# The last step of a gated graph network, taken one graph at a time, with the second last result shared by ScalarE and GpSimd

**Trace summary.** The page is one execution under the profiler, slowest core; times in us unless marked ns, Lnnn a source line. Parts: engine busy times, 40 slices in busy tenths (PEclk is TensorE's granted clock), DMA queues, the critical chain, the costliest instruction groups (busy, mean ns, idle before and its releaser), DMA issues.

```text
span 403.2 us, 6712 instructions
## 1 busy us (share of the span) xinstructions
PE 394.0 (98%) x2155; PEld 213.4 (53%) x2155; DVE 343.6 (85%) x638; ACT 305.9 (76%) x491; POOL 272.7 (68%) x245
## 2 busy tenths in 40 slices
PE   7899999999999999999999999999999999999994
PEld 6445555555555555555555555555555555555552
DVE  5998988888888898889898898898899778786876
ACT  4887878697876787878786787978787766777663
POOL 4787576666678668667768768776867745445645
PEclk9999999999999999999999999999999999999998
DMA  7675472827243747465553639472743443443243
GB/s 236 155 147 139 62 174 47 165 43 168 54 79 79 158 81 172 88 132 90 145 80 78 154 63 162 94 158 52 158 70 63 85 90 49 91 42 66 52 80 104
DMA packets 125151, 42.35 MB, mean 105 GB/s; under 512 B 99062, under 2 KB 125116, under 8 KB 125116
## 3 DMA queue, kind: packets, MB, share of 16 engines
q1 hardware_dynamic: 124496, 41.63, 50.9%
q10 hardware_dynamic: 620, 0.30, 0.3%
HBM read 13.34 MB, written 4.19 MB: 43 GB/s over the span
## 4 chain that ended last, share of the span: by engine, by line
PE 91%; DVE 4%; ACT 2%; issue 1%; DMA 1%; POOL 0%; DVEq 0%
PE p_agg L409 17%; PE p_r L426 8%; PE p_z L427 8%; PE p_r L428 8%; PE p_r L427 8%; PE p_z L428 8%; PE p_z L426 8%; PE p_in L428 4%; PE p_in L427 4%; PE p_in L426 4%; PE p_hn L428 4%; PE p_hn L426 4%; PE p_hn L427 4%; ACT h L501 1%; DMA xs<-in_x 1%
## 5 line engine op out<-in xcount | busy, mean ns | idle before, releaser
L962 POOL TENSOR_TENSOR hT<-h,hT 128x512 f16<-128x512 f32 x77 | 89.5, 1162 | 109.9 <-ACT hT L587 109.8
L972 POOL TENSOR_TENSOR zh<-z,h 128x512 f32<-128x512 f32 (+1 forms) x81 | 111.3, 1374 | 4.4 <-ACT z L581 3.3
L409 PE MATMUL p_agg<-A,hN 128*128 128x256 f16 x640 | 82.9, 273 | 0.5 <-DVE A L817 0.4
L525 ACT ACTIVATE agg<-p_agg 128x512 f16<-128x512 f32 x80 | 47.7, 597 | 37.7 <-PE p_agg L409 37.0
L409 PEld LDWEIGHTS p_agg<-A,hN 128*128 128x128 f16 x640 | 62.5, 98 | 25.4 <-issue 1.7
L843 DVE TENSOR_TENSOR ru<-ru,p_in 128x512 f32<-128x512 f32 (+1 forms) x81 | 55.0, 679 | 24.0 <-PE p_in L428 23.7
L581 ACT ACTIVATE z<-p_z,bias_rz,scales 128x512 f32<-128x512 f32 x79 | 61.3, 776 | 10.3 <-PE p_z L428 10.3
L574 ACT ACTIVATE ru<-p_r,bias_rz,scales 128x512 f32<-128x512 f32 x80 | 60.9, 761 | 2.6 <-PE p_r L428 2.6
L890 DVE SCALAR_TENSOR_TENSOR ru<-p_hn,bias_hn,ru 128x512 f32<-128x512 f32 x80 | 59.3, 742 | 0.7 <-ACT ru L574 0.5
L809 DVE TENSOR_TENSOR agg<-p_agg,agg 128x512 f16<-128x512 f32 x80 | 54.5, 681 | 1.3 <-ACT agg L525 1.3
L559 ACT ACTIVATE p_s<-ru,bias,scales 128x512 f32<-128x512 f32 (+1 forms) x49 | 37.9, 773 | 18.0 <-DVE ru L843 17.8
(11 more groups left out here) (130 smaller groups left out, 759.4 us busy)
## 6 DMA issues: line engine op xcount, KB each, us to landing
adj_in<-in_adj SPq DMA_DIRECT2D x16, 512.0 KB, 4.2
xs<-in_x SPq DMA_DIRECT2D x16, 256.0 KB, 4.3
out<-adj_in SPq DMA_DIRECT2D x14, 256.0 KB, 2.5
hN<-hT SPq DMA_TRANSPOSE x77, 3.1
h<-in_L_gnn_weight SPq DMA_DIRECT2D x1, 320.0 KB, 5.2
hT<-hN SPq DMA_TRANSPOSE x16, 3.1
out<-adj_in ACTq DMA_DIRECT2D x1, 256.0 KB, 2.4
out<-h SPq DMA_DIRECT2D x2, 128.0 KB, 2.4
```

The source lines that it names most:

```text
L409: t = nc.tensor.matmul(p_agg[w][:, b * N:(b + 1) * N], hN[:, pair, part, 2 * b + hf, :], A[:, pair, 2 * b + hf, :], start=(m == 0), stop=( ...
L962: nc.gpsimd.tensor_tensor(hT[:, pair, 1, :], h[:, pair, :], hT[:, pair, 0, :], ALU.subtract).then_inc(s_lo, 1)
L972: nc.gpsimd.tensor_tensor(zh[k % 2][:, cols], z[k % 2][:, cols], h[:, slot(k), cols], ALU.mult).then_inc(s_zh, 1)
```

**Timings so far.**

| | us |
|---|---|
| time, median of 3 runs (405.1 to 405.17) | 405.15 |
| the profiled execution's own time | 405.02 |
| its span | 403.2 |
| TensorE busy in the span | 394.0 |
| VectorE busy | 343.6 |
| ScalarE busy | 305.9 |
| GpSimd busy | 272.7 |
| last matmul of step 79's z starts at | 396.51 |
| tanh of the last graph (256 columns, ScalarE): start, length | 397.29, 0.56 |
| a 256-column sigmoid of z (ScalarE): start, length | 396.83, 0.56 |
| last result's output DMA, median from issue to landing | 2.4 |

**Reference program.**

```python
h = jnp.maximum(_layernorm(x, axis=-1), 0.0)      # x: (32, 256, 128)
A = (adj != 0).astype(x.dtype)                    # (32, 256, 256)
for l in range(5):
    m = jnp.einsum('bnd,de->bne', h, weight[l])
    agg = jnp.einsum('bij,bid->bjd', A, m)
    gi = agg @ w_ih.T + b_ih                      # split in i_r, i_z, i_n
    gh = h @ w_hh.T + b_hh                        # split in h_r, h_z, h_n
    r = sigmoid(i_r + h_r)
    z = sigmoid(i_z + h_z)
    n = tanh(i_n + r * h_n)
    h = (1.0 - z) * n + z * h
out = x + h * mask[..., None]
```

**Modification.** In the last step alone, TensorE takes r, `p_hn`, `p_in` and z for the first graph, and then the same for the second, in the same four banks (z had a second bank before). Each product of the second graph waits until the first graph's values in that bank have been read. The sigmoid of r and VectorE's two instructions on it are in halves too. The second graph's new state is computed as n + z(h - n) by VectorE (three instructions) in place of (z - 1)n, then zh - that (two on VectorE, one on GpSimd). The result of step 78 is scaled by the mask on ScalarE, in four instructions, and added to x on GpSimd, in two; its DMA goes out on ScalarE's queue. Step 76's output DMA moves from ScalarE's queue to SyncE's.

```diff
-EARLY = 1
+SHARED = 1
@@ TensorE
+                    if k == STEPS - 1:
+                        wait(pe, s_agglo, k + 1)
+                        for i, cols in cuts(k):
+                            wait(pe, s_r, k + i)
+                            products(p_r, 0, WT, (hi, lo), True, False, cols)
+                            products(p_r, 0, V, (ahi, alo), False, True, cols).then_inc(s_pr, 1)
+                            wait(pe, s_t, k + i)
+                            products(p_hn, 2, WT, (hi, lo), True, True, cols).then_inc(s_phn, 1)
+                            wait(pe, s_u, k + i)
+                            products(p_in, 2, V, (ahi, alo), True, True, cols).then_inc(s_pin, 1)
+                            wait(pe, s_z, k + i)
+                            products(p_z, 1, WT, (hi, lo), True, False, cols)
+                            products(p_z, 1, V, (ahi, alo), False, True, cols).then_inc(s_pz, 1)
+                        last_state(SHARED, *LAST[SHARED])
+                        return
...
-                    if k == STEPS - 1:
-                        wait(pe, s_u, k)
-                        products(p_in, 2, V, (ahi, alo), True, True).then_inc(s_pin, 1)
-                        wait(pe, s_z, k)
-                        products(p_z, 1, WT, (hi, lo), True, False, slice(0, N))
-                        products(p_z, 1, V, (ahi, alo), False, True, slice(0, N)).then_inc(s_pz, 1)
-                        last_state(EARLY, *LAST[EARLY])
-                        products(p_z2, 1, WT, (hi, lo), True, False, slice(N, COLS))
-                        products(p_z2, 1, V, (ahi, alo), False, True, slice(N, COLS)).then_inc(s_pz, 1)
-                        return
@@ ScalarE
+            def shared_mask():
+                o, c0, c1 = LAST[SHARED]
+                wait(act, s_ty, SHARED + 1)
+                for c in range(c0, c1):
+                    m = slot(o) * CH + c
+                    t = nc.scalar.activation(y_last[o - (STEPS - DIRECT)][:, c, :], p_last[SHARED][:, c * D:(c + 1) * D],
+                                             ACT.Copy, scale=mask_t[:, m:m + 1])
+                    if c % 2:
+                        t.then_inc(s_shared_mask, 1)
...
                         candidate(k - 1, i, cols)
-                        if k == STEPS and i == 0:
-                            last_gate(1)
+                if k == STEPS:
+                    gate_z(STEPS - 1, 1)
+                    shared_mask()
...
+                if real(k):
+                    gate_z(k)
                 if k == STEPS - 1:
-                    last_gate(0)
-                elif real(k):
-                    gate_z(k)
+                    gate_r(k, 1)
@@ VectorE
             def last_steps(k):
                 one, two = cuts(STEPS - 1)
-                o, c0, c1 = LAST[EARLY]
                 sums(STEPS - 1)
-                last_result(EARLY, o, c0, c0 + 2, c1)
+                reset_state(STEPS - 1, 1)
+                sums(STEPS - 1, 1)
                 minus_n(k, *one)
                 new_state(k, *one)
-                last_result(EARLY, o, c0 + 2, c1, c1)
-                minus_n(k, *two)
-                new_state(k, *two)
+                state_less_n()
+                last_new_state()
@@ GpSimd
                 if k == STEPS - 1:
                     residual(LAST_SPLIT)
+                    o, c0, c1 = LAST[SHARED]
+                    for i, c in enumerate(range(c0, c1, 2)):
+                        part = y_last[o - (STEPS - DIRECT)][:, c:c + 2, :]
+                        pool.wait_ge(s_shared_mask, i + 1)
+                        t = nc.gpsimd.tensor_tensor(part, part, xs[:, slot(o), c:c + 2, :], ALU.add)
+                    t.then_inc(s_shared, 1)
```

More of the change, by code:

```diff
@@ L118, in gnn_program @@
         p_last = [p_agg[0], p_agg[1], p_agg[0], p_r]
-        p_z2 = p_y
         p_n = [p_y, p_s]
@@ L182, in gnn_program @@
         s_yd = sem("y_direct_ready")
+        s_shared_mask = sem("shared_result_masked")
+        s_shared = sem("shared_result_ready")
         block = ctx.enter_context(nc.Block())
@@ L314, in step @@
                 for i, (o, c0, c1) in enumerate(LAST):
-                    if o == k - 2:
-                        wait(sp, s_yd, i + 1)
+                    if o == k - 2 and i != SHARED:
+                        wait(sp, s_yd, i + 1 - (i > SHARED))
                         sp.dma_start(out_v[slot(o), :, c0:c1, :], y_last[o - (STEPS - DIRECT)][:, c0:c1, :]
                                      ).then_inc(s_out_last[i], 16)
+                if k == STEPS:
+                    o, w = LAST_SPLIT, LAST_SPLIT % 2
+                    wait(sp, s_y, end_count(o) + 1)
+                    sp.dma_start(out_v[slot(o)], y[w].rearrange("p (c d) -> p c d", c=CH)
+                                 ).then_inc(s_out[w], 16)
             load_first_x(0)
@@ L385, in last_state @@
                 wait(pe, s_hnew, o + 1 + (c0 > 0))
-                wait(pe, s_yd, i - 1)
+                if i == SHARED + 1:
+                    pe.wait_ge(s_yd, 1)
                 for c in range(c0, c1):
@@ L414, in step @@
                 for i, (o, c0, c1) in enumerate(LAST):
-                    if o == k - 2 and i != EARLY:
+                    if o == k - 2 and i != SHARED:
                         last_state(i, o, c0, c1)
@@ L560, in candidate, with gate_r, gate_z @@
                                      bias=bias[:, 2:3], scale=scales[:, 2:3]).then_inc(s_n, 1)
[L562 to L572, removed]
+            def shared_mask():
[7 more added lines that the diff above has]
+                        t.then_inc(s_shared_mask, 1)
+            def gate_r(k, i=0):
+                cols = cuts(k)[i][1]
+                wait(act, s_pr, k + 1 + i)
                 wait(act, s_n, k - 1)
-                nc.scalar.activation(ru[k % 2][:, :], p_r[:, :], ACT.Sigmoid, bias=bias_rz[:, 0:1],
+                nc.scalar.activation(ru[k % 2][:, cols], p_r[:, cols], ACT.Sigmoid, bias=bias_rz[:, 0:1],
                                      scale=scales[:, 2:3]).then_inc(s_r, 1)
-            def gate_z(k):
-                wait(act, s_pz, k + 1)
+            def gate_z(k, i=0):
+                cols = cuts(k)[i][1]
+                wait(act, s_pz, k + 1 + i)
                 wait(act, s_hnew, k - 1)
-                nc.scalar.activation(z[k % 2][:, :], p_z[:, :], ACT.Sigmoid, bias=bias_rz[:, 1:2],
+                nc.scalar.activation(z[k % 2][:, cols], p_z[:, cols], ACT.Sigmoid, bias=bias_rz[:, 1:2],
                                      scale=scales[:, 2:3]).then_inc(s_z, 1)
@@ L638, in step @@
                     first_state(*p, range(2, 4))
[L639 to L643, removed]
+                if k == STEPS + 1:
+                    o, c0, c1 = LAST[SHARED]
+                    act.wait_ge(s_shared, 1)
+                    act.dma_start(out_v[slot(o), :, c0:c1, :], y_last[o - (STEPS - DIRECT)][:, c0:c1, :]
+                                  ).then_inc(s_out_last[SHARED], 16)
             start()
@@ L776, in direct_result, with last_result @@
                 for i, (o, c0, c1) in enumerate(LAST):
-                    if o == k - 2:
-                        last_result(i, o, c0, c1, c1)
-            def last_result(i, o, c0, c1, done):
+                    if o == k - 2 and i != SHARED:
+                        last_result(i, o, c0, c1)
+            def last_result(i, o, c0, c1):
                 pair = slot(o)
@@ L788, in last_result @@
                         mask_t[:, m:m + 1], xs[:, pair, c, :], ALU.mult, ALU.add)
-                if c1 == done:
-                    t.then_inc(s_yd, 1)
+                t.then_inc(s_yd, 1)
             def moments_of(q, w):
@@ L835, in new_state, with reset_state @@
                                                ALU.mult, ALU.add).then_inc(s_hnew, 1)
[L837 to L843, removed]
+            def reset_state(k, i=0):
+                w, cols = k % 2, cuts(k)[i][1]
+                wait(dve, s_phn, k + 1 + i)
+                wait(dve, s_r, k + 1 + i)
+                nc.vector.scalar_tensor_tensor(ru[w][:, cols], p_hn[:, cols], bias_hn[:, :], ru[w][:, cols],
+                                               ALU.add, ALU.mult).then_inc(s_t, 1)
@@ new lines, in sums, with state_less_n @@
+            def sums(k, i=0):
+                w, cols = k % 2, cuts(k)[i][1]
+                wait(dve, s_pin, k + 1 + i)
+                wait(dve, s_t, k + 1 + i)
+                nc.vector.tensor_tensor(ru[w][:, cols], ru[w][:, cols], p_in[:, cols], ALU.add).then_inc(s_u, 1)
+            def state_less_n():
+                k, w, cols = STEPS - 1, (STEPS - 1) % 2, cuts(STEPS - 1)[1][1]
+                wait(dve, s_n, k + 2)
+                nc.vector.scalar_tensor_tensor(p_s[:, cols], n_home(k, 1)[:, cols], -S_H, h[:, slot(k), cols],
+                                               ALU.mult, ALU.add).then_inc(s_v, 1)
@@ new lines, in last_new_state @@
+            def last_new_state():
```

(13 more changed lines are left out.)

**After the run.** Change in run time: +0.14%.

The changed kernel takes 405.70 us (median of 20 runs, 405.49 to 405.91), the kernel before 405.12 us (20 runs, 405.0 to 405.2). The ratio is 1.0014, with a 95% interval of 1.0008 to 1.002: 0.58 us slower, and outside the predicted range, whose upper end was 405.5. The profiled execution's span is 403.9 us against 403.2.

A forecast was written before the change was run, and what follows sets the result against it. TensorE bounds most of the span, VectorE's waits the rest from 392.05 us. The last state comes about 0.2 us earlier, the shared result partly takes that back, end -0.2 to +0.2 us: 405.05 us, between 404.6 and 405.5.

The forecast's parts named there:

- TensorE bounds the kernel up to 392 us, and nothing of that changes: Most of the span: TensorE bounds it, unchanged; from 392.05 us the chain of waits is VectorE's, changed only in its last 5 us.
- VectorE's work: VectorE from 395.02 us: 1.2 us of result instructions removed, 0.42 and about 0.1 added; last state about 0.2 us earlier.
- the step from a reset to the sum that needs it: VectorE's last step: reset (adds bias to `p_hn`, multiplies by r), taken as 0.43 us, then sum (adds `p_in`), 0.38.
- the new wait for TensorE: Second graph's hidden product waits until the reset's first half has read the bank; VectorE idles about 0.25 us, to near 396.1.
- ScalarE's and GpSimd's share: Step 78's result: ScalarE free about 398.0, four copies end 399.5 to 399.9, GpSimd's second addition 400.2 to 400.6 us.
- the extra instruction: VectorE in the last step: one added 256-column instruction, 0.42 us.
- the cut reset: VectorE in the last step: the reset (bias added to `p_hn`, times r) cut in two, about 0.1 us added.
- The step that failed: Kernel's end: step 78's 256 KB leave last, about when the old last result was ready; end moves -0.2 to +0.2 us.
- The strongest way to slower: Kernel's end: GpSimd's additions end at 400.7, the large transfer collides with the last two, 0.7 us late, 406.0 us.

**Why the prediction was wrong.**

The main cause of the 0.58 us: one 256 KB output transfer, of step 78's result, is issued 0.88 us later than the one that stood in its place (400.32 against 399.44), between the last state's two of 128 KB and no longer ahead of them. The DMA engines move nothing from 400.0 to 400.6 us, are only three quarters busy from 400.6 to 401.8, and move the last bytes at about 402.8 us in place of 402.4. Shown by runs: the changed kernel with this transfer issued 0.85 us earlier (GpSimd's additions left out) took 404.94 us; with it sent in two halves, the first half early, 405.15; without it, 404.37; and the old kernel with its own 256 KB transfer held back, and nothing else touched, went from 405.06 to 405.49. The runs show that the late issue costs the time; how the loss divides among the idle stretch, the dip behind it and the landing is read from single traces.

The change of 0.14% is within the 0.2% that had the chance of 0.85, but 405.70 us is above the forecast range of 404.6 to 405.5.

- **TensorE bounds the kernel up to 392 us, and nothing of that changes: right.** The profile after shows the same busy time to 0.5 us (394.5 against 394.0), and the chain goes over to VectorE at 392.15.
- **VectorE's work: direction right, size small.** The forecast was that the last state comes about 0.2 us earlier. Against the start of the first reset, the last result came 0.07 us earlier. The mis-sized term was the step from a reset to the sum that needs it: 0.57 and 0.58 us from start to start, where 0.43 was taken. Only the second counted, by 0.15 us, as the new wait for TensorE hid the first: the second reset starts at 396.19 (396.09 without this trace's offset of 0.10), and near 396.1 was said.
- **ScalarE's and GpSimd's share: right in time.** ScalarE was free a little later than said (the copies began at 398.19, 398.0 was said) and faster: they ended at 399.32 (399.5 to 399.9 was said). The second addition ended at 400.29 (400.2 to 400.6 was said). Moving the result took 1.2 us of instructions from VectorE, and the sum showed correctly that most of it was needed for the wait, the extra instruction and the cut reset.
- **The step that failed: "its 256 KB leave last, about when the old last result was ready, and the end moves by -0.2 to +0.2 us".** It took the end as a fixed 2.8 us behind the last result or its like, whatever else is moving. By the time of issue alone that nearly holds: 400.32 plus the 2.4 us that such a transfer took before is 402.7, just where the old last one landed. But it took 3.0 us, because the last state's second 128 KB, issued 0.13 us behind it, shared the DMA engines with it; that transfer took 2.7 us in place of 2.3. In the old kernel ScalarE's queue had the DMA engines nearly alone (92% of their time from 400.5 to 401.5 us), and its 256 KB were through in about 1.0 us; in the change the 384 KB of the two queues move together, from 401.3 to 402.8. The end after the last result grew from 2.82 to 3.49 us, 0.42 of it until the last bytes move and 0.25 behind them, which stays open. The sum had no term for bytes and their start: 512 KB take 1.8 us at the 290 GB/s of a full window in either kernel, but the old one moved them without a pause from 400.5 us, and the change from 400.7 with a pause near 401.3.
- **The strongest way to slower** named the right mechanism, a collision of the large transfer with the last two, and a delay of 0.7 us. But it was tied to additions that end at 400.7. They ended at 400.29, and the collision came all the same, so it belonged in the likeliest case and in the range. Its delay of 0.7 us is near the 0.67 by which the end after the last result grew; no sum was given for it, so that the two are close is luck.
- **A gain that couldn't be collected.** The old kernel's DMA engines were already full from 400.6 to 402.3. With the late transfer left out, the time from the last result to the end is 2.32 us against the old 2.82. So an earlier last result could hardly have bought its full 0.2 us even without the collision, as bytes were waiting, too. This is read from the traces; no run moved the last result alone.

The Trainium skill, "DMA: Bandwidth & Descriptors", section "Issuing engines are not separate DMA queues", says that transfers started by different engines run on the same 16 DMA engines and interleave. The trace agrees: the two queues together move 288 GB/s in the window from 401.8 to 402.4 us, no more than ScalarE's queue nearly alone moves in the old kernel (291 GB/s from 400.5 to 401.5 us). Moving the result to ScalarE's queue thus gave it no bandwidth of its own. By the section "Anatomy of one DMA" of the same page, whose fit is for another path of issue (2.0 us plus the bytes at 436 GB/s), a 256 KB transfer would take about 2.6 us by itself, an estimate; the traces have 2.4 without the collision and 3.0 with it, and the traces decide.

The Trainium skill, "Perfetto Trace Analysis", section "DMA Optimizations", says that where DMA engines are generally idle, splitting a DMA may let part of it start sooner and the whole end sooner. The changed kernel with its late transfer sent in two halves agrees, at 405.15 against 405.70 us, though here the engines were idle in one stretch and busy in the next.

What stays open: the spans of the two profiled executions differ by 0.70 us, of which 0.10 lies ahead of the change, -0.07 in the computation and 0.67 behind it; the medians differ by 0.58. The 0.10 need not belong to the change: the old kernel with its transfer held back has the same instructions up to there, and its trace has them 0.23 us later than the old kernel's; the three variants of the changed kernel have them from 0.14 us earlier to 0.22 later. Open too are the 0.25 us between the last bytes and the end.

**What to carry to other kernels.**

At the end of a kernel, price output transfers by bytes and not only by latency: add up what is still to be moved after each moment, when the first of it can start and whether the next is there in time, and look in the windows for a stretch in which the DMA engines stand idle while results are being made. Work moved off the critical engine isn't free because its new engines are idle; if its result leaves later, it competes with the last transfer, and here 0.9 us of delay in a result that nothing waits for cost 0.58 us. A result that is made in pieces may be better sent in pieces, so that there is always something to move: with only that, the time was back at 405.15 us.

**What the runs showed of the hardware.**

- Output transfers of this layout (rows of 512 bytes, 128 partitions) fill the DMA engines at about 290 GB/s, on one queue (291 GB/s, 400.5 to 401.5 us in the old kernel) or on two (288 GB/s, 401.8 to 402.4 in the change). A 128 KB one landed 1.8 us after issue by itself, and in 2.2 to 2.7 us where a 256 KB one had been issued up to 1.1 us ahead of it.
- From 0.8 to 1.0 us pass from a transfer's issue until the idle DMA engines move its bytes: in the change, the last state's first transfer was issued at 399.82, and its bytes began at 400.70; the two issued at 400.32 and 400.45 began at 401.3. So an idle stretch at the end is set by issues nearly a microsecond ahead of it.
- Two transfers in place of one cost ScalarE's queue more issue time, 0.47 and 0.50 us against 0.49 for the one, and that didn't show in the time.
